# Score range pass: one minimum per two tiles, sums and differences in separate PSUM tensors, a ring of four absolute values

**Profiler page.** The page is one execution under the profiler, slowest core; times in us unless marked ns, Lnnn a source line. Parts: engine busy times, 40 slices in busy tenths (PEclk is TensorE's granted clock), DMA queues, the critical chain, the costliest instruction groups (busy, mean ns, idle before and its releaser), DMA issues. The chain is left out here.

```text
span 5769.5 us, 93018 instructions
## 1 busy us (share of the span) xinstructions
PE 4319.6 (75%) x23438; PEld 1947.8 (34%) x23439; DVE 4906.2 (85%) x12198; ACT 3782.9 (66%) x4355; POOL 727.0 (13%) x853
## 2 busy tenths in 40 slices
PE   1167677777768888778888888888888842699999
PEld 0022000000013333333333333333333321686678
DVE  4682899999989999999999999999999977534555
ACT  1136344444459999999999999999999922211111
POOL 6300222222200000000000000000000000260035
PEclk9986555555557777777777777777777755699999
DMA  3202000000000000000000000000000002422233
GB/s 61 38 3 38 9 6 6 6 6 6 6 4 2 2 2 2 2 2 2 2 2 2 2 2 2 2 2 2 2 2 2 1 1 62 144 77 70 76 94 100
DMA packets 103351, 123.43 MB, mean 21 GB/s; under 512 B 17473, under 2 KB 90274, under 8 KB 103010
## 3 DMA queue, kind: packets, MB, share of 16 engines
q1 hardware_dynamic: 84866, 85.01, 5.3%
q0 software_dynamic: 18432, 37.77, 2.8%
HBM read 64.52 MB, written 58.20 MB: 21 GB/s over the span
## 5 line engine op out<-in xcount | busy, mean ns | idle before, releaser
L989 DVE SCALAR_TENSOR_TENSOR ex<-sq,sc,pw 128x1024 f32<-128x1024 f32 x768 | 980.4, 1277 | 19.1 <-ACT sq L922 18.5
L626 PE MATMUL sps<-kpair,st 16*128 16x512 f16 x1536 | 780.1, 616 | 283.3 <-DVE rx L657 268.2
L878 PE MATMUL rem<-lev,ident 128*128 128x512 f16 x1536 | 764.2, 498 | 215.1 <-ACT sq L922 129.4
L947 ACT ACTIVATE lnp<-ex,esum 128x1024 f32<-128x1024 f32 x768 | 894.0, 1164 | 0.0
L929 ACT ACTIVATE rat<-lnp,sc 128x1024 uint16<-128x1024 f32 x768 | 892.3, 1162 | 0.1
L922 ACT ACTIVATE sq<-rem,sc 128x1024 f32<-128x1024 f32 x768 | 863.6, 1125 | 7.0 <-PE rem L879 6.7
L897 PE MATMUL trp<-identb,rmu 128*128 128x128 bf16 x6144 | 615.2, 260 | 331.1 <-DVE wT L1008 328.0
L640 ACT ACTIVATE dab<-sps 128x512 f32<-128x512 f32 x768 | 458.5, 597 | 605.0 <-PE sps L626 605.0
L879 PE MATMUL rem<-halv,mident 128*128 128x512 f16 x1536 | 791.7, 515 | 0.0
L897 PEld LDWEIGHTS trp<-identb,rmu 128*128 128x128 bf16 x6144 | 463.0, 116 | 833.8 <-DVE rmu L997 593.2
L888 PE MATMUL scp<-st 16*128 16x512 f16 x1536 | 632.7, 503 | 26.7 <-DMA st<-qk_scr 26.7
(11 more groups left out here) (260 smaller groups left out, 5740.0 us busy)
## 6 DMA issues: line engine op xcount, KB each, us to landing
xs_scr<-zero SPq DMA_DIRECT2D x17, 768.0 KB, 6.7
xr<-xs_scr SPq DMA_DIRECT2D x136, 96.0 KB, 1.9
ys_scr<-yo SPq DMA_DIRECT2D x136, 96.0 KB, 1.6
st<-qk_scr SPq DMA_DIRECT2D x192, 64.0 KB, 2.0
qk_scr<-qk SPq DMA_DIRECT2D x128, 48.0 KB, 1.7
x_scr<-xT SPq DMA_DIRECT2D x16, 384.0 KB, 3.5
xT<-x_scr SPq DMA_DIRECT2D x16, 384.0 KB, 4.1
out_h<-h SPq DMA_DIRECT2D x16, 384.0 KB, 2.8
```

The costliest lines, as they stand in the source:

```text
L626: ins = pe.matmul(sps[n % 4][:, c, :], stage[u][:, 0, n * P:(n + 1) * P], kpair[u][:, c, :], start=True, stop=True)
L878: pe.matmul(rem[:, cs], ident16[:, :], lev[m % 4][:, cs], start=True, stop=False)
L947: act.activation(lnp[m % 2][:, :], ex[m % 2][:, :], ACT.Ln, scale=esum[m % 4][:, 1:2]).then_inc(s_ln, 1)
L989: v.scalar_tensor_tensor(out=ex[m % 2][:, :], in0=sq[m % 2][:, :], scalar=s(KAPPA), in1=pw2[m % 2][:, :].bitcast(BF16), op0=ALU.add, op1=A ...
```

**Old kernel.**

| what | us |
|---|---|
| kernel, median of 3 | 5778.9 |
| profiled execution, its own time | 5771.27 |
| profiled execution, span | 5769.5 |
| first score matmul of the range pass starts at | 595.9 |
| last minimum of the range pass starts at | 1647.7 |
| VectorE busy over the whole span | 4906.2 (85%) |
| TensorE busy over the whole span | 4319.6 (75%) |

**Reference program.**

```python
B, N, C = x.shape                      # 8, 1024, 192; 12 heads of 16
q, k, v = (qkv[0], qkv[1], qkv[2])
attn = jnp.einsum('bhnd,bhmd->bhnm', q, k) * attn_scale
attn, a_scale = fq_act(attn)           # scale from attn.min(), attn.max() over everything
attn = log_int_softmax(attn, a_scale)  # subtracts the maximum of each row
```

**Patch.** Tiles are taken two at a time. Two PSUM tensors (`sps`) hold the sums of a pair of tiles, two more (`sdf`) the differences, each of two banks. TensorE makes both differences of a pair, then both sums; ScalarE takes the absolute value of 128x1024 in one instruction, into a ring of four tiles that are twice as long. VectorE does the row maximum as before, once for each tile, and one minimum for the pair, over 1024 elements, since the minimum is wanted only over everything. The minimum writes its unused elementwise result to one tensor, `both`. The waits of VectorE are counted anew. Besides, the semaphores of the small cross-partition reductions are made once, at the top, and not in each section; these other hunks are left out here.

```diff
-        rmin = sbR("rmin", [P, BH, TPB], F32)
+        rmin = sbR("rmin", [P, BH, TPB // 2], F32)
...
-            dab = [sb4(f"dab{k}", [P, N // 2], F32) for k in range(4)]
-            sums = [sb4(f"sums{k}", [P, 2, N // 2], F32) for k in range(2)]
-            rx = [sb4(f"rx{k}", [P, 2, TPB], F32) for k in range(2)]
-            sps = [ps4(f"sps{k}", [P, 2, N // 2]) for k in range(4)]
+            dab = [sb4(f"dab{k}", [P, 2, N // 2], F32) for k in range(4)]
+            sums = [sb4(f"sums{k}", [P, N // 2], F32) for k in range(2)]
+            both = sb4("sums_pair", [P, 2, N // 2], F32)
+            rx = [sb4(f"rx{k}", [P, 1, TPB], F32) for k in range(2)]
+            rn = [sb4(f"rn{k}", [P, 1, TPB // 2], F32) for k in range(2)]
+            sps = [ps4(f"sps{k}", [P, 2, N // 2]) for k in range(2)]
+            sdf = [ps4(f"sdf{k}", [P, 2, N // 2]) for k in range(2)]
...
                     pe.sem_inc(s_tn, 4)
+                    pe.sem_inc(s_ab, 2)
...
-                            for n in range(TPB):
-                                k = i * 16 + u * 8 + n
-                                pe.wait_ge(s_tn, k + 1)
+                            for n in range(HP):
+                                k = i * 2 * HP + u * HP + n
                                 for c in (1, 0):
-                                    ins = pe.matmul(sps[n % 4][:, c, :], stage[u][:, 0, n * P:(n + 1) * P],
-                                                    kpair[u][:, c, :], start=True, stop=True)
-                                ins.then_inc(s_mm, 1)
+                                    pe.wait_ge(s_ab if c else s_tn, k + (1 if c else 3))
+                                    for t in range(2):
+                                        q = (2 * n + t) * P
+                                        ins = pe.matmul((sdf if c else sps)[n % 2][:, t, :], stage[u][:, 0, q:q + P],
+                                                        kpair[u][:, c, :], start=True, stop=True)
+                                    ins.then_inc(s_df if c else s_mm, 1)
...
-                                act.wait_ge(s_mm, i * 16 + u * 8 + n + 1)
-
-                                act.activation(dab[n % 4][:, :], sps[n % 4][:, 1, :], ACT.Abs).then_inc(s_ab, 1)
+                                act.wait_ge(s_df, k + 1)
+
+                                act.wait_ge(s_tn, k + 1)
+                                act.activation(dab[n % 4][:, :, :], sdf[n % 2][:, :, :], ACT.Abs).then_inc(s_ab, 1)
...
-                                v.wait_ge(s_ab, k + 1)
-
-                                v.wait_ge(s_tx, k + 3)
-                                v.wait_ge(s_tn, k + 3)
-                                v.sem_inc(s_seen, 1)
-                                v.tensor_tensor_reduce(out=sums[n % 2][:, 0, :], in0=sps[n % 4][:, 0, :], in1=dab[n % 4][:, :],
-                                                       scale=1.0, scalar=-3e38, op0=ALU.add, op1=ALU.max,
-                                                       accum_out=rx[u][:, 0, n:n + 1]).then_inc(s_tx, 1)
-                                v.tensor_tensor_reduce(out=sums[n % 2][:, 1, :], in0=dab[n % 4][:, :], in1=sps[n % 4][:, 0, :],
+                                v.wait_ge(s_ab, k + 3)
+                                v.wait_ge(s_mm, k + 1)
+
+                                v.wait_ge(s_tn, k + 4)
+                                for t in range(2):
+
+                                    v.wait_ge(s_tx, 2 * k + t + 1)
+                                    v.sem_inc(s_seen, 1)
+                                    v.tensor_tensor_reduce(out=sums[t][:, :], in0=sps[n % 2][:, t, :], in1=dab[n % 4][:, t, :],
+                                                           scale=1.0, scalar=-3e38, op0=ALU.add, op1=ALU.max,
+                                                           accum_out=rx[u][:, 0, 2 * n + t:2 * n + t + 1]).then_inc(s_tx, 1)
+                                v.tensor_tensor_reduce(out=both[:, :, :], in0=dab[n % 4][:, :, :], in1=sps[n % 2][:, :, :],
                                                        scale=1.0, scalar=-3e38, op0=ALU.subtract, op1=ALU.max,
-                                                       accum_out=rx[u][:, 1, n:n + 1]).then_inc(s_tn, 1)
+                                                       accum_out=rn[u][:, 0, n:n + 1]).then_inc(s_tn, 1)
```

More of the change, by code:

```diff
@@ L92, in tower_kernel @@
         s_seen = sem("waited")
+        s_stat = sem("stat_ready")
+        s_red = sem("stat_reduced")
         (GX, GN, SX, IX, TX, SH, IH, TH, SO, IO, TO, SP_, IP, TP, C_ATT, BETA, M_, MINV, MOFF, CAP, BHALF,
@@ L270, in tower_kernel @@
             s_ch = sem1("w_vector_chain")
-            s_g = sem1("w_stat_ready")
-            s_gr = sem1("w_stat_reduced")
             s_lnin = sem1("w_ln_in")
@@ L286, in _ @@
                 def _(g):
-                    g.wait_ge(s_g, 1)
-                    g.partition_all_reduce(sc[:, GX:GX + 2], g2[:, :], P, bass.bass_isa.ReduceOp.max).then_inc(s_gr, 1)
+                    g.wait_ge(s_stat, 1)
+                    g.partition_all_reduce(sc[:, GX:GX + 2], g2[:, :], P, bass.bass_isa.ReduceOp.max).then_inc(s_red, 1)
                 @block.scalar
@@ L324, in _ @@
                     ch.link(v.tensor_tensor(g2[0:CH, :], cst[:, 0, 0:2], cst[:, 1, 0:2], ALU.max))
-                    v.sem_inc(s_g, 1)
+                    v.sem_inc(s_stat, 1)
                     for c in range(2):
@@ L328, in _ @@
                     v.sem_inc(s_ws, 1)
-                    v.wait_ge(s_gr, 1)
+                    v.wait_ge(s_red, 1)
                     quant_params(ch, v, s(GX), s(GN), SX, IX, TX)
@@ L400, in tower_kernel @@
             s_ch = sem2("h_chain")
-            s_g = sem2("h_stat")
-            s_gr = sem2("h_reduced")
             with nc.Block() as block:
@@ L462, in _ @@
                     ch.link(v.tensor_reduce(g2[:, 1:2], hm[:, 1, :], axis=AX.X, op=ALU.min, negate=True))
-                    v.sem_inc(s_g, 1)
-                    v.wait_ge(s_gr, 1)
+                    v.sem_inc(s_stat, 1)
+                    v.wait_ge(s_red, 2)
                     quant_params(ch, v, s(GX), s(GN), SH, IH, TH)
@@ L470, in _ @@
                 def _(g):
-                    g.wait_ge(s_g, 1)
-                    g.partition_all_reduce(sc[:, GX:GX + 2], g2[:, :], P, bass.bass_isa.ReduceOp.max).then_inc(s_gr, 1)
+                    g.wait_ge(s_stat, 2)
+                    g.partition_all_reduce(sc[:, GX:GX + 2], g2[:, :], P, bass.bass_isa.ReduceOp.max).then_inc(s_red, 1)
         with ExitStack() as st:
@@ L588, in tower_kernel @@
             s_ldfree = sem4("s1_stage_free")
+            s_df = sem4("s1_differences_made")
             s_mm = sem4("s1_scores")
@@ L591, in tower_kernel @@
             s_tx = sem4("s1_tile_max")
-            s_tn = sem4("s1_tile_min")
+            s_tn = sem4("s1_pair_min")
             s_mx = sem4("s1_copied")
+            HP = TPB // 2
             with nc.Block() as block:
@@ L621, in _ @@
                             pe.wait_ge(s_kp, i * 4 + u * 2 + 2)
-                            for n in range(TPB):
-                                k = i * 16 + u * 8 + n
-                                pe.wait_ge(s_tn, k + 1)
+                            for n in range(HP):
+                                k = i * 2 * HP + u * HP + n
                                 for c in (1, 0):
-                                    ins = pe.matmul(sps[n % 4][:, c, :], stage[u][:, 0, n * P:(n + 1) * P],
-                                                    kpair[u][:, c, :], start=True, stop=True)
-                                ins.then_inc(s_mm, 1)
-                            pe.wait_ge(s_mm, i * 16 + u * 8 + 8)
+                                    pe.wait_ge(s_ab if c else s_tn, k + (1 if c else 3))
[4 more added lines that the diff above has]
+                                    ins.then_inc(s_df if c else s_mm, 1)
+                            pe.wait_ge(s_mm, i * 2 * HP + u * HP + HP)
                             pe.sem_inc(s_ldfree, 1)
@@ L642, in _ @@
                 @block.vector
                 def _(v):
-                    v.sem_inc(s_tx, 4)
+                    v.sem_inc(s_tx, 2)
                     with v.Fori(0, BH // 2) as i:
                         for u in range(2):
-                            for n in range(TPB):
-                                k = i * 16 + u * 8 + n
-                                v.wait_ge(s_ab, k + 1)
-                                v.wait_ge(s_tx, k + 3)
-                                v.wait_ge(s_tn, k + 3)
-                                v.sem_inc(s_seen, 1)
-                                v.tensor_tensor_reduce(out=sums[n % 2][:, 0, :], in0=sps[n % 4][:, 0, :], in1=dab[n % 4][:, :],
-                                                       scale=1.0, scalar=-3e38, op0=ALU.add, op1=ALU.max,
-                                                       accum_out=rx[u][:, 0, n:n + 1]).then_inc(s_tx, 1)
```

(39 more changed lines are left out.)

**Predicted.** VectorE was taken to bound the range pass, so the end moves with it: +89 - 31 = +58 us, and a little for extra semaphore work, giving 5843 us, range 5815 to 5885.

**Outcome.** The kernel now needs 1.1% more time.

The changed kernel takes 5840.5 us, the median of 4 runs (5837.2 to 5842.1), beside 5778.8 us before (5772.9 to 5780.1). The ratio is 1.0108 with a 95% interval of 1.009 to 1.0125: 61.6 us slower. The span of the profiled execution went from 5769.5 to 5838.9 us, and nearly all of that arose in the range pass: its last `rmin` copy starts at 1648.7 us before and at 1712.1 us after.

What follows compares the result with a forecast made beforehand.

Steps and rivals of the forecast that it cites:

- What bounds the range pass: Range pass: VectorE bounds it, busy 1024 of 1053 us; TensorE (780) and ScalarE (459) stay hidden.
- The saving: One minimum over 1024 elements costs about 1.14 us instead of 1.22, saving 31 us over 4 pairs in 96 heads.
- The strict wait: Before a pair's first maximum, VectorE waits for every earlier minimum to complete: 288 x 0.31 = 89 us added.
- The other side: The wait passes while the accumulator read drains, costing under 0.1 us: about 5760 us; chance 0.08 of over 0.2% faster.

**Why the prediction was right, and where a step of it missed.**

The changed kernel was forecast at 64 us more than before and measured at 61.6. The mechanism was right: a wait for VectorE's own last minimum costs more than the merged minimum saves. That the number came so close is partly good luck: the wait was priced too low, one effect was not seen, and the two errors cancelled.

- **What bounds the range pass.** The prediction said VectorE, with TensorE and ScalarE hidden. That held. In the changed kernel TensorE still sat idle 324 us until VectorE's minima let it make the next sums. The profile puts 36.3 us of VectorE's idle time down to TensorE, 47 times up to 0.8 us, each at the loop's turn. That is not a lack of sums: in one such place, a maximum that starts at 1015.19 us, "released" by the sums that TensorE began at 1014.00, those sums were of the pair after; its own had begun at 1011.26, right after the minimum two pairs back, and VectorE's queue, which had the loop's branch to execute first, computed the count for a wait of this pair only at 1014.8.
- **The saving.** One minimum over 1024 elements was to cost 1.14 us for 1.22, 31 us in all. It costs 1.14 us from start to start, and the saving came to 27 us: each merged minimum saves 0.074 us and not 0.08, 28 us in all, and the maxima became 2 us dearer.
- **The strict wait, the main cause of the measured outcome.** The changed count makes the first maximum of a pair wait until the last minimum is complete, because the minimum writes its unused result to a single tensor. The prediction took the price from the first copy at a head's end, which waits for the last minimum, too: 0.31 us, 288 times, 89 us, and about 6 us for more semaphore work. It measured 0.37 us, 107 us in all. With a second tensor, so that the count could be relaxed, the kernel took 5750.4 us, 21 us less than before and not 62 more. With nothing but such a wait for the last minimum put into the kernel before, three times in each head, that one took 5829.7 us against 5771.6. With the same wait standing ahead of the minimum instead of ahead of the two maxima, the changed kernel took 5746.9 us. The copy was no exact gauge, since the price depends on what VectorE's queue does behind the wait: in the kernel before with that wait added it was 0.28 us, with one 21 ns semaphore instruction behind it; in the changed kernel a 46 ns register computation and the gap behind it make it 0.37. Ahead of the copy stand a semaphore instruction and a 69 ns computation, but the copy starts 0.05 us after the last of these, and the maxima start 0.13 us after theirs; why is not known. In the changed kernel, where only one computation stands ahead of it, that copy starts 0.24 us after the read and not 0.31.
- **What was missed.** The prediction took the boundary between heads, from the last accumulator read of one to the first maximum of the next, as unchanged. It shrank by 15 us in all: within a loop turn from 1.20 to 0.75 us, while the one at the turn grew from 1.19 to 1.33. The first copy lasted 0.80 us on average before and 0.27 after, an eight-element instruction that takes 0.17 when alone. It doesn't finish while GpSimd prepares the keys of a coming head (it ends 0.03 us after GpSimd), and in the slower kernel GpSimd is done sooner relative to VectorE. With GpSimd held back until the copy is done, the copy took 0.172 us in every head of both kernels, and the kernel before fell by 22 us, from 5768.0 to 5746.2. With GpSimd held back likewise the changed kernel, whose copies were short already, took 5837.3 us for 5840.5.
- **The other side.** The rival, a wait that is passed while the read drains and leaves the kernel at 5760 us, did not happen; with the wait truly out of the way the kernel took 5750.4 and 5746.9 us beside a kernel before of 5771.6.

By the averages over the traces, 107 - 27 - 15 = 65 us arose in the range pass, for 62 between the medians of the whole kernel. The boundary at the loop's turn is 1.2 to 1.3 us in every kernel, whether the copy is short or long. In the traces VectorE's queue is at work over its later part: from the start of the loop's branch to the next maximum it takes 0.68 us before and 0.85 after, with the counts of the next waits in between. No run altered that work, so this much is read and not tested.

**What to carry to other kernels.**

Merging two short instructions into one saves only the fixed cost of one (0.07 us here), while a wait that asks an engine for its own last instruction costs 0.28 to 0.37 us; so when a ring or a scratch tensor shrinks to one, look at what its count of completed instructions has become. Put such a wait ahead of the instruction that needs it and behind ones that don't: here that turned 62 us lost into 25 us won. And a tiny instruction that lasts several times its shortest duration is probably waiting for something: compare its end with the ends of the other engines.

**What the runs showed of the hardware that was not expected.**

- A VectorE instruction over 128x8 elements lasted up to 1.13 us beside GpSimd and 0.171 to 0.173 us when GpSimd was kept away, and the profile books the difference as VectorE's busy time and not as a wait. VectorE's busy time in the range pass fell by 47 us with the change, and these copies alone fell by 51, from 76.8 to 26.0 us; that was GpSimd being done sooner, and no work saved.
- The engine's wait for itself was dear. The Trainium skill, on the page "VectorE: DVE Perf Modes", section "The DRAIN you can't avoid", reports eight `tensor_copy` that took the same time with a semaphore after each and with one after the last alone. For the instruction of this kernel the measurement differs, and it decides: the fused instruction with an accumulator read lets the next one start 0.07 us before its own end is booked, and a wait for its completion adds 0.28 us (the kernel before with such a wait added) or 0.37 us (the changed kernel).
- Register arithmetic for a wait's count (46 ns) cost time where it came behind a wait that ended last, and the traces show it in the open at the loop's turn, too; elsewhere the queue did it while the engine worked.
